# A wait for the first x ahead of four small loads on ScalarE's DMA queue, in a LoRA and mixture-of-experts kernel

## What was changed

ScalarE still issues the load of `w_a` at once. It then waits until all of group 0 of x has landed, and issues its other four loads after that.

```diff
         @block.scalar
         def _(act):
             act.dma_start(w_a[:, :, :], cond_a).then_inc(w_a_loaded, 16)
+            act.wait_ge(x_loaded[0], 16)
             act.dma_start(index_sb[:, :], adapter_index).then_inc(adapter_loaded, 16)
             act.dma_start(scaling_sb[:, :], scalings).then_inc(adapter_loaded, 16)
             act.dma_start(w_b[:, :], cond_b).then_inc(w_b_loaded, 16)
             act.dma_start(w_gate[:, :, :], gate).then_inc(w_gate_loaded, 16)
```

## The computation

```python
# cond: dense 256x256 layer plus a rank-16 adapter, one of 8 chosen per block of 128 tokens
H = einsum('btd,od->bto', x, W)
xa = einsum('btd,brd->btr', x, A[adapter_idx])
delta = einsum('btr,bor->bto', xa, Bm[adapter_idx]) * scalings[adapter_idx]
h = H + delta
# ffn: top 4 of 32 experts per token
logits = h @ gate_w.T
w = softmax(logits) at the top 4 of sigmoid(logits), normalised
large = moe(h, Wg, Wu, Wd, cw_large)      # 32 experts, inner size 96
small = moe(h, cWg, cWu, cWd, cw_small)   # 16 chunks (pairs of experts), inner size 128
out = x + large + 0.05 * small            # x: 16 x 128 x 256, fp32
```

## The kernel as it stood

| | |
|---|---|
| time, median of 3 | 337.74 us (337.7 to 338.1) |
| time of the profiled execution | 338.89 us |
| its span in the profile | 337.0 us |
| TensorE busy | 286.6 us (85%) |
| VectorE busy | 221.4 us (66%) |
| ScalarE busy | 166.0 us (49%) |
| DMA share, span 0 to 5.7 us | 0.65, 199 GB/s |
| DMA share, 5.7 to 9.4 us | 0.90, 314 GB/s |
| DMA share, 9.4 to 13.4 us | 1.22, 444 GB/s |

### Profiler output for the unedited kernel

The page is one execution under the profiler, slowest core; times in us unless marked ns, Lnnn a source line. Parts: engine busy times, 40 slices in busy tenths (PEclk is TensorE's granted clock), DMA queues, the critical chain, the costliest instruction groups (busy, mean ns, idle before and its releaser), DMA issues.

```text
span 337.0 us, 7003 instructions
## 1 busy us (share of the span) xinstructions
PE 286.6 (85%) x1847; PEld 246.6 (73%) x1847; DVE 221.4 (66%) x699; ACT 166.0 (49%) x487; POOL 212.3 (63%) x293
## 2 busy tenths in 40 slices
PE   3999967889999999999999999999999999960000
PEld 1466635637888888999999999999999999950000
DVE  1467888746888887665666666666665666530894
ACT  0446546663555554455565566556655565640000
POOL 8005999065888888677777777777677777640000
PEclk9999997679999999999999999999999999995555
DMA  7998999421222232333333334333333333347998
GB/s 224 422 409 310 374 396 412 157 65 54 70 71 88 70 92 71 101 112 123 108 117 116 123 106 125 112 119 108 105 107 115 119 123 107 122 151 264 397 412 335
DMA packets 19381, 59.06 MB, mean 175 GB/s; under 512 B 4560, under 2 KB 7376, under 8 KB 19216
## 3 DMA queue, kind: packets, MB, share of 16 engines
q1 hardware_dynamic: 11040, 35.00, 27.0%
q0 software_dynamic: 7584, 23.31, 22.1%
q10 hardware_dynamic: 720, 0.30, 0.5%
HBM read 42.87 MB, written 15.73 MB: 174 GB/s over the span
## 4 chain that ended last, share of the span: by engine, by line
PE 81%; DMA 7%; DVE 7%; SPq 2%; issue 1%; ACT 0%; POOLq 0%; DVEq 0%; ACTq 0%
PE bank L1270 17%; PE bank L1286 12%; PE bank L1334 8%; PE bank L1323 8%; PE bank L1279 6%; PE bank L1246 5%; DMA y_back<-y_rows 4%; PE bank L1320 4%; PE bank L1113 3%; PE bank L1301 3%; PE bank L1101 3%; PE bank L1303 3%; PE bank L1121 2%; SPq L422 2%; PE bank L1207 2%; PE bank L1133 2%
## 5 line engine op out<-in xcount | busy, mean ns | idle before, releaser
L491 POOL DMA_INDIRECT y_rows<-y_sb,scatter_index x79 | 79.9, 1011 | 32.7 <-issue 15.3
L484 POOL DMA_INDIRECT h_tile<-h_rows,gather_table x79 | 78.1, 989 | 34.9 <-issue 19.8
L1270 PE MATMUL bank<-w_high,tileT_high 128*128 (+1 forms) x158 | 70.5, 446 | 0.0
L1286 PE MATMUL bank<-w_large_up,tileT 128*128 x252 | 62.1, 328 | 0.0
L1054 DVE COPY hiddenT<-bank 96x128 f32<-96x128 f32 (+1 forms) x79 | 24.8, 314 | 49.3 <-PE bank L1303 48.0
L663 ACT ACTIVATE hiddenT_high<-bank 128x128 fp32r<-128x128 f32 x79 | 21.9, 278 | 47.2 <-DVE hiddenT L1054 47.2
L1270 PE MATMUL bank<-w_low,tileT_high 128*128 (+1 forms) x158 | 44.5, 281 | 0.0
L1014 DVE TENSOR_TENSOR tileT_low<-tileT,tileT_high 128x256 fp32r<-128x256 f32 x79 | 33.6, 426 | 15.8 <-ACT tileT_high L657 15.8
L692 ACT ACTIVATE y_sb<-bank,h_tile 128x256 f32<-128x256 f32 x63 | 29.9, 475 | 28.2 <-PE bank L1334 28.2
L479 POOL TENSOR_SCALAR row_hot<-iota_half,slot_row,token_value 128x128 f16<-128x128 f16 x36 | 30.4, 858 | 21.0 <-DVE slot_row L874 21.0
L1286 PEld LDWEIGHTS bank<-w_large_up,tileT 128*128 128x128 f32 x252 | 38.1, 190 | 0.3 <-issue 0.2
(11 more groups left out here) (200 smaller groups left out, 595.9 us busy)
## 6 DMA issues: line engine op xcount, KB each, us to landing
y_back<-y_rows SPq DMA_DIRECT2D x16, 512.0 KB, 10.2
w_large_up<-large_up SPq DMA_DIRECT2D x8, 768.0 KB, 11.0
w_small_up<-small_up SPq DMA_DIRECT2D x1, 4096.0 KB, 15.3
w_large_down<-large_down SPq DMA_DIRECT2D x8, 512.0 KB, 11.5
h_rows<-h_sb SPq DMA_DIRECT2D x4, 640.0 KB, 6.5
xT<-x_blocks SPq DMA_DIRECT2D x4, 512.0 KB, 6.8
w_small_down<-small_down SPq DMA_DIRECT2D x8, 256.0 KB, 11.5
x_back<-x_rows SPq DMA_DIRECT2D x4, 512.0 KB, 6.3
```

The source lines that it names most:

```text
L484: pool.indirect_dma_start(h_tile[:, t % H_RING, :], None, h_dram[:, :], bass.IndirectOffsetOnAxis(gather_table[:, t:t + 1].bitcast(U32), 0))\
L491: pool.indirect_dma_start(y_dram[:, :], bass.IndirectOffsetOnAxis(scatter_index[:, j:j + 1].bitcast(U32), 0), y_sb[:, j, :], None).then_in ...
L1270: last = pe.matmul(out, rows[:, j, part, :], rhs(w, part), start=t < MIXED and c == 0 and n == 0, stop=c == KC - 1 and n == len(small) - 1 ...
L1286: pe.matmul(halves[:, :, 0:INTER], tileT[:, j, c, :], w_large_up[:, bass.ds(e, 1), c, :].rearrange("p o (h i) -> p (o h) i", h=2), start=c ...
```

## On the chip

New time over old: 1.0096, so slower.

The changed kernel took 342.22 us (median of 13, 340.61 to 343.36), the kernel before 338.1 us beside it (337.7 to 340.61). The ratio is 1.0096, with a 95% interval of 1.0074 to 1.0117: slower by about 3.2 us, where 1.7 us had been forecast. The two medians lie further apart, 4.1 us, as nine of the 13 executions of the kernel before took 337.7 to 338.4 us and four took 339.7 to 340.6; the means of all executions, 341.99 and 338.68 us, lie 3.3 us apart. On the first median of before that is 337.74 x 1.0096 = 341.0 us, against a forecast of 339.4. The profiled execution of after took 343.17 us, the third longest of 13; its span of 341.3 us is 4.3 us over the 337.0 us before, so this one execution shows more than the usual loss.

A forecast was written before the change was run, and what follows sets the result against it. The prediction took the kernel as bound first by memory, then TensorE, then VectorE's routing. Late scalings, 1.9 us (middle of 0.9 and 3.0), less 0.2 us for earlier x, added 1.7 us: 339.4 us, range 337.7 to 341.4.

The forecast's parts named there:

- The cause of the delay: At the first project_b: scalings issued at about 6.1 us land at 11.3 to 13.5, past the slack, costing 0.9 to 3.0 us.
- The direct term: Ahead of the first project_b: late scalings cost 1.9 us, less 0.2 us for the earlier x, so 1.7 us.
- slack of 1.4 us: Before the first project_b: scaling of xa done at 12.00, project_b starts at 13.40, so scalings may land 1.4 us later for nothing.
- earlier x: At the start: x may land 0.1 to 0.3 us sooner without the small packets beside it; 0.2 us was taken off.
- the clock: Behind TensorE's new idle time ahead of the first project_b, TensorE might run slower; this widened the range upward, with no size.

## Afterwards

### Why the prediction had the direction right and the size too small

- **The cause of the delay was right.** It was forecast that the scalings would land too late for the first group's scaling of xa, hold up the first project_b, and that nothing later would give the time back. With the index and the scalings issued ahead of the wait, and only w_b and the gate behind it, the kernel took 338.6 us against 338.88 us before (ratio 0.9997): the whole cost is gone. This is the main cause of the measured 3.2 us (342.22 against 338.1 us, ratio 1.0096): the small loads that VectorE's scales need landed at 11.0 instead of 9.05 us, which is later than the slack allowed, and the first project_b and all behind it came 0.94 us later.
- **The direct term was set too high.** The prediction let the scalings land 3.3 us (1.9 + 1.4) later than before, took off a slack of 1.4 us, and 0.2 us for an earlier x. They took 6.0 us from issue to landing, inside the 5.2 to 7.4 us that it gave, but x landed so early that ScalarE issued them at 4.96 and not at 6.1. So the early x was worth 1.1 us to the scalings, and the scaled xa was done only 1.96 us later (13.96 against 12.00). The slack was smaller than thought: 1.4 us was counted up to the start of project_b, but where xa comes last TensorE still took 0.14 us to start, and 1.96 instead of 1.72 us for project_b, which leaves 1.4 - 0.14 - 0.24 = 1.02 us. The net delay was 1.96 - 1.02 = 0.94 us in this profile, not 1.7. Over the four profiles with the index and the scalings behind the wait, the first project_b ended 0.94 to 1.41 us later than the 15.12 us of before.
- **The step that failed was the clock.** The prediction said that TensorE "might run slower behind" its idle time, and put that into the range and nothing into the sum. Behind the idle time it ran at the full clock, granted 1.00 until 46 us. What came was a fall 32 us later: the last group's project_b took 3.73 instead of 1.93 us and its gate's matmuls 3.63 instead of 1.99, at a granted clock of 0.50 instead of 1.00. Before, the clock fell just behind these matmuls, at about 51 us; after, at about 46 us, in an idle time of 2.5 us that both kernels have. So 0.9 us of delay grew to 3.9 us by the end of the routing in the profiled execution, and 4.23 of its 4.3 us were lost ahead of the first tile.
- **Two errors partly cancelled.** The direct term was 0.3 to 0.8 us too high, and the clock, which stood at nothing in the sum, went the other way. That the forecast of 339.4 us came within 1.6 us of 341.0 is partly luck.
- **Whether the delay brings the fall is likely, not shown.** With four matmuls of zeros ahead of the first project_b of the kernel before, the same 0.9 us of delay without wait and without idle time, the kernel took 1.0049 of before (1.0021 to 1.0077), and in its profiled execution, the longest of ten, the clock fell in the last project_b too (2.93 us). With the changed kernel's own idle time filled it took 1.0057 of before, beside 1.0081 for the changed kernel in the same comparison. In all four profiles with a first project_b at 14.1 us or later and no fill in the routing stage, the last project_b was slow; in the two with it at 13.40 and 13.56 us it wasn't. But between these two, almost alike at the start, the first fall came at 51.3 and at 55.5 us, so it moves by 4 us without the delay as well. With TensorE's idle times in the routing stage filled, both kernels ran the last project_b in 1.93 us.
- **What stays open.** The direct delay is 0.94 to 1.41 us in the profiles, so about 2 of the 3.2 us are left; that they are the clock's is argued by subtraction and from the 3.4 us in the profile, not shown over all executions. The mean granted clock of the executions doesn't account for them: of the 52 executions of the kernel before that ran beside the experiments, the 14 with a mean under 0.925 had a median of 340.6 us and the others 338.7; of 23 executions of the changed kernel, in its two timings, 13 had a mean under 0.925, with a median of 342.8 us, and the others 341.0. So at alike mean clock the changed kernel is still 2.3 us longer. A fall that comes earlier, on matmuls that others wait for, would do that at the same mean, but no profile was compared with another of the same mean clock. With the routing stage filled in both kernels the difference was 1.0041 against 0.9969, larger than the 1 us that was expected; in the profiles it was 2.4 us, of which 1.05 are the delay, 0.76 the half clock ahead of the first tile, and 0.6 lie behind it, unexplained. Whether the 1.8 us of idle time adds something of its own isn't settled either, as 1.0057 and 1.0081 have overlapping intervals.

### What to carry to other kernels

A small load is late by its time from issue to landing, not by its bytes: half a KB took 6 us while large loads were under way, so a wait ahead of it has to be weighed against the slack of its first reader, and only the loads with slack (here w_b and the gate) may stand behind it. A delay on the chain may cost more than its length where TensorE later works in short bursts between idle times, as here 3.2 us for 0.94 to 1.41: look up, in the windows, where the granted clock falls, and ask which matmuls stand just ahead of that place. With TensorE's idle times there filled with matmuls, the changed kernel's last project_b ran at full clock in the profiled execution; the kernel before, whose last project_b had it already, took 0.9969 of its time, at the edge of what was measurable (0.9939 to 1.0000), and the filled changed kernel was still 1.0041 of before.

### What the hardware did that I had not expected

- In the kernel with 0.9 us of delay the granted clock fell at 46.4 us and not at 51.3, ahead of matmuls that took 3.4 us more at 0.50; the work of these matmuls is the same in both kernels, and so is the idle time of 2.5 us ahead of them. In the three other kernels with 0.9 to 1.4 us of delay and no fill in the routing stage it fell at 46.8 to 48.1 us, in the other one without the delay at 55.5; there is one profile of each.
- The scalings, 0.5 KB, took longer to land than the index, 8 KB, issued just ahead of them: 7.4 against 5.2 us before, and 6.0 against 5.7 us after. Under "DMA: Bandwidth & Descriptors", Queues, rings and completion order, the Trainium skill says that a load's semaphore is written only after all earlier writes of the same DMA engine, those of other queues included. That fits a small load whose landing follows SyncE's traffic; no run here separates it from the other waits.
- Idle time of TensorE of 1.83 us at 12.3 us brought no lower clock, 2.5 us at 44 us ended with one in the same execution. In the kernel before, 2.55 us at the same place did not: the clock stayed at 1.00 until 51.3 us. Between its two idle times the changed kernel's TensorE had worked without a gap from 14.1 to 44 us at 1.00.
